# A graph network with residual norms: first index lists, offsets and digits made ahead of the node stages, and one ScalarE copy moved ahead of two others

**Profile.** The page is one execution under the profiler, slowest core; times in us unless marked ns, Lnnn a source line. Parts: engine busy times, 40 slices in busy tenths (PEclk is TensorE's granted clock), DMA queues, the critical chain, the costliest instruction groups (busy, mean ns, idle before and its releaser), DMA issues.

```text
span 3652.8 us, 79229 instructions
## 1 busy us (share of the span) xinstructions
PE 3125.6 (86%) x22125; PEld 2257.7 (62%) x22287; DVE 2233.2 (61%) x6414; ACT 1319.6 (36%) x3403; POOL 2528.7 (69%) x2661
## 2 busy tenths in 40 slices
PE   3399999997489999976899999998999999999983
PEld 1188888886488899965455555555555555555543
DVE  5688888885500000018677777777777777777767
ACT  5366666664200000004333333333333333333330
POOL 4566666664577777764777777777777777777765
PEclk9999999998699999988999999999999999999995
DMA  7355455555255555542455555555555555555552
GB/s 205 106 175 165 167 176 175 174 175 188 71 183 195 201 206 193 210 151 64 128 146 145 147 145 144 147 145 144 147 145 147 146 147 145 146 149 144 146 137 71
DMA packets 291048, 560.67 MB, mean 153 GB/s; under 512 B 65717, under 2 KB 178610, under 8 KB 282978
## 3 DMA queue, kind: packets, MB, share of 16 engines
q1 hardware_dynamic: 204082, 376.46, 31.2%
q0 software_dynamic: 86832, 182.82, 20.2%
HBM read 344.93 MB, written 214.10 MB: 153 GB/s over the span
## 4 chain that ended last, share of the span: by engine, by line
PE 63%; issue 10%; DMA 8%; DVE 7%; POOL 7%; ACT 3%; DVEq 1%; ACTq 0%; SPq 0%; POOLq 0%
PE bank_d L1143 23%; PE bank_a L1030 12%; PE bank_a L1005 9%; POOL got L720 6%; DMA got<-table,idx_win 6%; PE bank_d L1018 6%; PE bank_c L1052 4%; PE bank_b L1111 3%; PE bank_a L1119 2%; ACT got L880 2%; PE bank_c L1119 2%; DVE region L1485 1%; DMA region<-dst_rows,head_idx 1%; POOL got L710 1%; PE bank_b L1044 1%
## 5 line engine op out<-in xcount | busy, mean ns | idle before, releaser
L720 POOL DMA_INDIRECT got<-table,idx_win x1452 | 1376.6, 948 | 483.2 <-issue 367.1
L1143 PE MATMUL bank_d<-region 128*128 128x512 bf16 x5718 | 1337.9, 384 | 8.8 <-issue 0.4
L720 POOL DMA_INDIRECT got<-table,idx_turn x992 | 945.3, 953 | 459.4 <-issue 311.1
L1143 PEld LDWEIGHTS bank_d<-region 128*128 128x128 bf16 x5880 | 582.7, 99 | 632.3 <-issue 26.0
L1542 DVE TENSOR_SCALAR region<-bank_d 128x512 bf16<-128x512 bf16 x1960 | 705.2, 415 | 53.6 <-PE bank_d L1143 35.2
L880 ACT ACTIVATE got<-got,wgt_t 128x128 f32<-128x128 f32 x1452 | 463.8, 390 | 313.8 <-DMA got<-table,idx_win 312.5
L874 ACT COPY rows<-bank_b 128x512 f32<-128x512 f32 x403 | 236.2, 586 | 823.6 <-PE bank_b L1111 816.2
L1553 DVE TENSOR_TENSOR_SCAN scan<-mask,scan,bank_a 128x512 f32<-128x512 bf16 x241 | 308.4, 1279 | 191.2 <-PE bank_a L1119 191.0
L1485 DVE TENSOR_SCALAR region<-bank_d,cell_t 128x294 bf16<-128x294 bf16 x1116 | 404.5, 362 | 0.0
L1052 PE MATMUL bank_c<-region 128*128 128x294 bf16 x1116 | 326.7, 293 | 55.3 <-DVE region L1485 52.0
L1444 DVE TENSOR_TENSOR_SCAN scan<-region,scan,bank_d 128x96 f32<-128x96 bf16 x60 | 24.8, 414 | 551.2 <-PE bank_d L1018 549.1
(11 more groups left out here) (186 smaller groups left out, 3185.2 us busy)
## 6 DMA issues: line engine op xcount, KB each, us to landing
scan_rows<-rows SPq DMA_DIRECT2D x403, 256.0 KB
mask<-max_mask SPq DMA_DIRECT2D x363, 128.0 KB
kept_counts<-region SPq DMA_DIRECT2D x16, 2646.0 KB
region<-kept_counts SPq DMA_DIRECT2D x16, 2646.0 KB
kept_counts<-xin SPq DMA_DIRECT2D x15, 2646.0 KB
xin<-kept_counts SPq DMA_DIRECT2D x15, 2646.0 KB
got<-table,idx_win POOLq DMA_INDIRECT x1452
got<-table,idx_turn POOLq DMA_INDIRECT x992
```

What stands on the lines that cost most here:

```text
L720: nc.gpsimd.indirect_dma_start(got[:, s, c, :], None, table[k][:, :], bass.IndirectOffsetOnAxis(ap=window[:, c:c + 1], axis=0))\
L1143: a = nc.tensor.matmul(pick_bank, parts[:, n, t, :], hot_src[:, t % HOTS, :], start=(t == 0 and n == 0), stop=(t == TILES - 1 and n == 2))
```

**Timings so far.**

- time, median of 3: 3655.92 us (3654.46 to 3663.14)
- the profiled execution: 3654.62 us, span 3652.8 us
- TensorE busy: 3125.6 us, 86%
- GpSimd busy: 2528.7 us, 69%
- VectorE busy: 2233.2 us, 61%
- ScalarE busy: 1319.6 us, 36%
- TensorE in the chain that ended last: 63%

**Reference program.**

```python
def gcn_conv(x, src, dst, W, b):          # src, dst with a self-loop of each node added
    h = x @ W.T
    deg = segment_sum(ones, dst, n)
    dinv = where(deg > 0, rsqrt(deg), 0)
    return segment_sum(h[src] * (dinv[src] * dinv[dst])[:, None], dst, n) + b

def layers_1_2(x): return gcn_conv(relu(gcn_conv(x, src, dst, W1, b1)), src, dst, W2, b2)

def layer_3(x):
    pooled = relu((x[src] * edge_weight[:, None]) @ pool_w.T + pool_b)
    aggregate = maximum(segment_max(pooled, dst, n), 0)
    return relu(concatenate([x, aggregate], -1) @ final_w.T + final_b)

x = layernorm(x + layers_1_2(x))
x = layernorm(x + layer_3(x))
```

**Modification.** The first index list and the offsets of layer 2 are made at the end of layer 1's edge stage, and the first three index lists and the digits of layer 3 at the end of layer 2's edge stage, both ahead of the node stage instead of after it. TensorE's turning of the first digits gets a wait of its own for the end of the node stage. In the node stage of layer 1 (k = 0) ScalarE copies the middle part of the group before ahead of its wait for the group's new rows, and so ahead of the two copies of those rows.

```diff
--- before.py
+++ after.py
@@ -923,12 +923,12 @@
                     n = i + k * TURNS
                     group = slice(None), bass.ds(i * TG, TG), slice(None)
                     if k == 0:
+                        if not (isinstance(i, int) and i == 0):
+                            part_mid_of(i - 1)
                         act.wait_ge(tab_ready, n + 1)
                         nc.scalar.copy(own[group], tab[:, :, :]).then_inc(own_done, 1)
                         act.wait_ge(own_done, i + 1)
                         nc.scalar.copy(parts[:, 0, bass.ds(i * TG, TG), :], own[group]).then_inc(part_hi[1], 1)
-                        if not (isinstance(i, int) and i == 0):
-                            part_mid_of(i - 1)
                         if isinstance(i, int) and i == TURNS - 1:
                             part_mid_of(i)
                         return
@@ -1157,6 +1157,7 @@
                                 back(first_group - 1, 1, blend_scanned, BLENDS)
                         back(first_group + SPARE - 1, (SPARE - 1) % 2, scanned[k], BLENDS * BLEND + SPARE)
 
+                    pe.wait_ge(half_kept, TURNS)
                     turn_digits(0)
                     blends(pe, body, rest)
                     pe.wait_ge(rows_ready[k], MIXED)
@@ -1414,7 +1415,8 @@
                         nc.vector.tensor_copy(idx_turn[:, h, :], src_t[:, bass.ds(i * TURN_CH, POOL_CH)])\
                            .then_inc(win_ready[k], 1)
 
-                    next_window(0, 0)
+                    if k == 0:
+                        next_window(0, 0)
 
                     def table_parts(j):
 
@@ -1451,15 +1453,15 @@
                         nc.vector.tensor_tensor_scan(scan[:, h, PC:TC], col_m[:, h, PC:TC], bank_a[:, h, 0:DC],
                                                      scan[:, h, PC - 1:PC], op0, op1).then_inc(scanned[k], 1)
 
-                    def offsets(i, h):
-
-                        wait(dve, turned[k], UNITS * (i - 1))
+                    def offsets(i, h, layer=k):
+
+                        wait(dve, turned[layer], UNITS * (i - 1))
                         nc.vector.tensor_tensor(
                             hot_off[:, h, :, :],
                             off_t[:, bass.ds(i * TURN_CH, POOL_CH)].rearrange("p (c l) -> p c l", l=1)
                             .to_broadcast([P, POOL_CH, WIN]),
                             iota_f[:, :].rearrange("p (a l) -> p a l", a=1).to_broadcast([P, POOL_CH, WIN]),
-                            ALU.is_equal).then_inc(off_ready[k], 1)
+                            ALU.is_equal).then_inc(off_ready[layer], 1)
 
                     def reuse(i, h, pair, first):
                         if not (isinstance(i, int) and i == FT - 1):
@@ -1469,7 +1471,6 @@
                         scan_dense(i, h)
 
                     if k == 1:
-                        offsets(0, 0)
                         turn_pairs(dve, reuse)
                         return
 
@@ -1497,6 +1498,8 @@
                     turn_pairs(dve, turn)
                     scan_dense(FT - 2, 1)
                     scan_gathered(FT - 1, 0, FT // 2, False)
+                    nc.vector.tensor_copy(idx_turn[:, 0, :], src_t[:, 0:POOL_CH]).then_inc(win_ready[1], 1)
+                    offsets(0, 0, 1)
                     scan_dense(FT - 1, 0)
 
                 def general():
@@ -1519,20 +1522,20 @@
 
                     turns(dve, ROUNDS, body)
 
+                def window(g, q):
+                    nc.vector.tensor_copy(idx_win[:, q % RING, :], src_t[:, bass.ds(g * GC, GC)])\
+                       .then_inc(win_ready[2], 1)
+
+                def make_digits(i):
+
+                    wait(dve, digit_turned, i)
+                    for c in range(GC):
+                        at = bass.ds((i * (BLEND + 1) + BLEND) * GC + c, 1)
+                        a = nc.vector.tensor_scalar(digit[:, c, :], low_row[:, :], low_t[:, at], tile_t[:, at],
+                                                    ALU.is_equal, ALU.mult)
+                    a.then_inc(digit_made, 1)
+
                 def mixed():
-                    def window(g, q):
-                        nc.vector.tensor_copy(idx_win[:, q % RING, :], src_t[:, bass.ds(g * GC, GC)])\
-                           .then_inc(win_ready[k], 1)
-
-                    def make_digits(i):
-
-                        wait(dve, digit_turned, i)
-                        for c in range(GC):
-                            at = bass.ds((i * (BLEND + 1) + BLEND) * GC + c, 1)
-                            a = nc.vector.tensor_scalar(digit[:, c, :], low_row[:, :], low_t[:, at], tile_t[:, at],
-                                                        ALU.is_equal, ALU.mult)
-                        a.then_inc(digit_made, 1)
-
                     def sources(i, q):
 
                         if q == 0:
@@ -1581,9 +1584,6 @@
                             gathered_scan(BLENDS * BLEND + q, BLENDS * (BLEND + 1) + q, q,
                                           BLENDS * (BLEND // RING) + q // RING + 1)
 
-                    make_digits(0)
-                    for q in range(RING):
-                        window(q, q)
                     dve.wait_ge(half_kept, TURNS)
                     for n in range(TURNS):
                         g = slice(n * TG, (n + 1) * TG)
@@ -1599,6 +1599,9 @@
 
 
                 if k == 1:
+                    for q in range(RING):
+                        window(q, q)
+                    make_digits(0)
                     dve.wait_ge(own_done, TURNS)
                 elif k == 2:
                     dve.wait_ge(x1_kept, TURNS)
```

**After the run.** The edit hardly moved the run time (-0.39%).

| | before | after |
|---|---|---|
| median, measured together | 3658.24 us (6 runs, 3654.46 to 3663.14) | 3644.85 us (6 runs, 3638.47 to 3647.38) |
| ratio, 95% interval | | 0.9961 [0.9948, 0.9974] |
| span of the profiled execution | 3652.8 us | 3644.9 us |

The change takes 0.39% off, with an interval of 0.26% to 0.52%: 10 to 19 us.

What follows compares the result with a forecast made beforehand. GpSimd's gather queue was taken as the bound where the change acts. Layer 2's 10 us and layer 3's 1.5 were summed as -11 us, less 1 for overlap: 3645.9; the prediction was 3645.5 us, range 3639 to 3652.

Steps and rivals of the forecast that it cites:

- The gather queue bounds layers 2 and 3, so an earlier start moves the end by as much: Layers 2 and 3: GpSimd's gathers run unbroken, one per 1.25 us in layer 2, so starting earlier ends equally earlier.
- Layer 2 gains 10 us, 4 from the list and 6 from the rounds: Layer 2's first gather: 4 us from waiting for the last table store instead of the index list, 6 from earlier rows.
- the rounds: Layer 1's node stage: VectorE loses a 3.13 us wait per round, meets the gathers (7 times 1.25 us); last group 6 us earlier.
- The store and GpSimd's branch: Before layer 2's first gather: the last table store, 3.44 us in the chain, counted as 4.5 us with GpSimd's branch.
- Layer 3 gains 1.5 us: Layer 3's start: at most one gather gets out before VectorE's bias additions; gain 1 to 2.5 us, say 1.5.
- One microsecond is lost to overlap: Deduction from the summed gain: 1 us for gathers that overlap the remaining VectorE copies.
- the added work costs nothing: Ahead of the node stages: the work added there lies in VectorE's waits, at no cost.
- The way to a slower kernel that the prediction named: Layer 2: earlier gathers meet 2.6 MB count loads at another phase, TensorE becomes the limit, 3668 us; slower given 0.04.

**Why the prediction was right, and where a size was off.**

**The result.** The kernel went from 3658.24 to 3644.85 us (ratio 0.9961, 0.9948 to 0.9974); 3645.5 had been forecast, with 3639 to 3652 as the range. The main cause: the indirect gathers of layers 2 and 3 run without a break on GpSimd's queue, one per 1.25 us, so the end of a layer follows the start of its gathers, but for up to 3.9 us lost at the end of layer 2. In the profiles, layer 2's first gather came 9.5 us sooner in its stage (84.7 us after the node stage's first gather instead of 94.3), and layer 3's fifth gather 5.9 us sooner (115.3 instead of 121.2). One moved ScalarE copy does most of the first, gathers no longer held by VectorE's additions 3.5 us of the second; the rest of the second is an earlier first gather.

**"The gather queue bounds layers 2 and 3, so an earlier start moves the end by as much": right in layer 3, in layer 2 up to TensorE's last wait.** In layer 2 the 496 gathers took 617.9 to 619.0 us from first to last start in all seven kernels. Holding TensorE for 6.94 us at the start of layer 2 left that layer at 632.76 us against 632.77, and the kernel at 3645.58 us. In layer 3 the last gather was followed by the node stage's first gather after 11.4 to 11.6 us in all seven kernels; in layer 2 that took 12.2 to 15.3 us, and part of the gain was lost there.

**"Layer 2 gains 10 us, 4 from the list and 6 from the rounds": right at the first gather, short at the layer's end.** The first gather came 9.5 us sooner, but the layer's end, read at the first gather of the node stage behind it, only 7.2. With the middle copy moved alone, the first gather came 7.8 us sooner and the kernel took 3647.24 us (0.9976, 0.9966 to 0.9985). Before, ScalarE made the middle part of one group behind two copies of the next group's rows, and VectorE, which makes the low part from it, stood about 3 us in each round but the last. With the copy ahead of them that wait went, and VectorE's rounds became bound by the 7 node gathers, as foreseen: the last table rows were ready 5.8 us sooner. With the list alone ahead, the first gather came 4.0 us sooner, but layer 2 ended only 0.1 us sooner in the profile, and the kernel took 3655.03 us (0.9993, 0.9983 to 1.0002), an interval that holds no gain as well as one of 4 us. So the 4 us of the list are shown at the first gather and not at the end. The two don't add: the list stood behind the parts, and the copy brings the parts forward too. On top of the copy the list is worth 1.7 us at the first gather, and nothing at the layer's end: that came 8.0 us sooner with the copy alone, 7.2 with both. The copy with layer 3's lists, and without layer 2's, was not run. The store and GpSimd's branch, counted as 4.5 us, took 3.12 and 1.84.

**"Layer 3 gains 1.5 us": the term that was mis-sized.** To the fifth gather it measured 5.9, and 6.3 with layer 3's lists and digits moved alone (3648.84 us; 0.9978, 0.9969 to 0.9988). The prediction saw that the first gather, 7.16 us long, lay beside seven additions of 7.1 us, and reckoned that an earlier start would get one gather out and leave the next one held to the end. Instead a stream that was already running kept going through the additions: the second, third and fourth gather took 1.70 to 1.85 us each, beside 0.94 undisturbed. So the stall was for the most part avoided, not shifted: from the first gather to the fifth it took 7.7 us instead of 11.2, where undisturbed gathers take 5.0. The first gather itself came 2.4 us sooner; the lists and digits account for 1.2 of that, and the rest is of the size (1 to 2 us) by which executions differ there. That the additions caused the stall was shown by putting them ahead of the lists in the kernel before: the first gather then took 0.94 us, although it started 9 us later in the stage.

**"One microsecond is lost to overlap" and "the added work costs nothing".** The first gathers of layer 2 took 1.00 and 0.94 us beside VectorE's last part: nothing lost there. With the list alone one gather took 1.79 us beside it, 0.85 more than the others. From layer 1's first gather to the node stage's first gather both kernels took 768.89 us: the list and offsets added there are free. With layer 3's lists and digits alone, the way from TensorE's last product of layer 2's edge stage to the node stage's first gather took 6.58 us, 6.57 before: these are free too.

**What layer 2 gave back.** The way from its first gather to its first node gather was 632.8 us instead of 630.4, and 634.3 with the list alone. The rows show where most of it went. After its last wait for gathered rows TensorE works without a pause to its last product. Counted from the same product near the end in each kernel, this took 28.0 us before, 29.7 after and 31.3 with the list alone. In the two slower ones a wait of 2.2 us lay just ahead, and behind it the granted clock was 0.50 to 0.51 (1.2 GHz) for 3.5 us or more; before, it was 1.00 (2.4 GHz) there. That is 1.7 of the 2.4 us and 3.3 of the 3.9. With layer 3's lists alone, where layer 2 is as before, it took 29.7 us too, so the moved list isn't needed for it. The way to a slower kernel that the prediction named (earlier gathers meet the count loads at another phase, TensorE waits longer, its own work becomes the limit, 3668 us) would look like this, but it cost 2.4 us and not more than the gain. Whether the phase against those loads decides where the last wait falls stays open.

**The forecast of the size.** The prediction's terms add up to 11.5 us, less 1 for overlap; it wrote 11 less 1, and forecast 10.4 us below the median of before that it knew, 3655.92. Measured together, the two kernels differ by 13.4 us; against 25 other executions of the kernel before (median 3656.81 us) the gain is 12.0. In the profiles layer 2's end gained 2.8 us less than the 10 forecast, layer 3 gained 4.4 more than its 1.5, and the 1 us of overlap was not lost. So the close hit is in part luck: misses of opposite sign. The chances of 0.45 for a gain above 0.3% and 0.51 for one within it were near even; the measured 0.39% lies above, its interval reaches down to 0.26%, and one outcome doesn't show that they were wrong.

**What to carry to other kernels.**

Find the queue that never pauses in a stage: starting it sooner can move the stage's end by as much, so read what its first instruction waited for and what that stood behind in program order. Then look at the stage's end as well: here another engine's last wait, and its slower clock behind it, took part of the gain back. An in-order engine that copies new data ahead of old data on which a third engine waits costs that wait in every round: here one moved copy gave 7.8 us at the first gather. Parts of a change that act on one wait don't add up: time each alone, and the whole without it where that can be done.

**What the runs showed of the hardware.**

- A gather issued 0.8 us after a run of seven VectorE additions (two SBUF inputs, 1.0 us each) had begun was held to their end: 7.16 us in the kernel before, with the middle copy alone and with layer 2's list alone. Gathers that followed one another when the run began took 1.69 to 1.85 us beside the same additions.
- The Trainium skill (SBUF — State Buffer, section "Who interferes with whom") says that a VectorE instruction with two SBUF inputs contends with a GpSimd instruction that reads SBUF, that the port pair which the two share is an exclusive lock, and that issue order decides who blocks. The gathers of 1.69 to 1.85 us would fit a lock held for one addition, being longer than 0.94 by less than that. The gather of 7.16 us does not follow from it: it outlasted several additions. Why a lone gather gets no turn between them, and a running stream does, no run here shows.
- GpSimd's pace of gathers differed between executions by 0.13%: 1.2486 us in layer 3 before, 1.2502 in the profiled execution of after, 1.2485 in the run of the same code with TensorE held. Over 1447 gathers that is 2.3 us, a sixth of what this change brings.
- At the end of layer 2's edge stage, 21 matmuls (128x216 bf16) took 2.10 us at a granted clock of 1.00 in the kernel before, and 3.94 us at 0.50 behind a wait of 2.22 us with layer 2's list alone.
